# Adding an attention output bias by an accumulating DMA instead of by TensorE, in an adaptive-norm attention and expert kernel

## The edit

The bias matmuls of `project`, the tiles `both`, `gao`, `gaoh` and `gaol` and the operations that filled them are gone. SyncE stores `ga * out_b`, repeated four times in a row, to DRAM scratch. In every step GpSimd issues one DMA that reads the next batch's row for all 128 partitions and adds it to that batch's slice of X in SBUF; `residual` waits for it. In step -1 GpSimd first waits for the stores of the modulation rows.

```diff
-            sp.wait_ge(mc_v, 14)
+            sp.wait_ge(mc_v, 12)
             sp.dma_start(modscr, modr[:, 0:3, :]).then_inc(mc_st, 16)
             sp.dma_start(gbscr, modr[:, 4, :]).then_inc(mc_st, 16)
-            sp.dma_start(gaoscr[0, :, :], gaoh[:, :].bitcast(F32)).then_inc(mc_st, 16)
-            sp.dma_start(gaoscr[1, :, :], gaol[:, :].bitcast(F32)).then_inc(mc_st, 16)
-            sp.wait_ge(mc_st, 64)
+            sp.dma_start(gaoscr.rearrange("b (j d) -> b j d", j=NJ), modr[:, 3:4, :].broadcast_to([B, NJ, D])).then_inc(mc_st, 16)
+            sp.wait_ge(mc_st, 48)
...
-            sp.wait_ge(gao_z, 1)
-            sp.dma_start(gao[0:2, :, :].bitcast(F32), gaoscr).then_inc(gao_ld, 16)
...
                 def project(n):
                     for j in (2 * n, 2 * n + 1):
                         o = ps[2 + n][:, j % 2 * D:(j % 2 + 1) * D]
-                        pe.matmul(o, both[:, :], gao[:, bass.ds(i, 1), :], start=True, stop=False)
                         for k in range(KH):
-                            mm = pe.matmul(o, gT[:, k, j * P:(j + 1) * P], owg[:, k, :], start=False, stop=(k == KH - 1))
+                            mm = pe.matmul(o, gT[:, k, j * P:(j + 1) * P], owg[:, k, :], start=(k == 0), stop=(k == KH - 1))
                     mm.then_inc(o_ps, 1)
...
-                dve.wait_ge(mc_v, 12)
-                dve.tensor_copy(gaoh[:, :], modr[:, 3, :]).then_inc(mc_v, 1)
-                dve.wait_ge(mc_v, 13)
-                dve.tensor_tensor(gaol[:, :], modr[:, 3, :], gaoh[:, :].bitcast(F32), ALU.subtract).then_inc(mc_v, 1)
...
             def residual(i):
+                dve.wait_ge(xb_r, i * 16 + 16)
                 for n in range(2):
...
-            pool.memset(gao[:, :, :].bitcast(F32), 0.0).then_inc(gao_z, 1)
...
+            def add_bias(b):
+
+                wait(pool, xb_r, b * 16)
+                hold(pool, xn_r, b + 1)
+                pool.dma_start(xb(b), gaoscr[bass.ds(b, 1), :].broadcast_to([P, NJ * D]), accum_op=ALU.add).then_inc(xb_r, 16)
+
             def step(i, q):
                 cur, nxt, prv, old, nx2 = has(i), has(i + 1), has(i - 1), has(i - 2), has(i + 2)
+                if isinstance(i, int) and i == -1:
+                    pool.wait_ge(mc_st, 48)
                 if nx2 or prv and nxt:
                     roots(i - 1 if prv else None, i + 2 if nx2 else None, i + 3)
                 if cur:
...
+                if nxt:
+                    add_bias(i + 1)
                 if isinstance(i, int) and i == B - 2:
                     scatter(i - 2, q, 0, SPLIT)
```

More of the change, by code:

```diff
@@ L117, in adaln_moe_kernel @@
         modscr = nc.dram_tensor("modscr", [B, 3 * D], F32, kind="Internal").ap()
-        gaoscr = nc.dram_tensor("gaoscr", [2, B, D], F32, kind="Internal").ap()
+        gaoscr = nc.dram_tensor("gaoscr", [B, NJ * D], F32, kind="Internal").ap()
         gbscr = nc.dram_tensor("gbscr", [B, D], F32, kind="Internal").ap()
@@ L164, in adaln_moe_kernel @@
         modr = sb("modr", [B, 5, D], stack=att)
[L165 to L168, removed]
         modb = [sb(f"modb{q}", [P, 3, D], stack=att) for q in range(2)]
@@ L239, in adaln_moe_kernel @@
         gv_l, gv_r = sem("gv_l"), sem("gv_r")
-        gao_z, gao_ld, o_ps, x1_r, x1_st = (sem(n) for n in ("gao_z", "gao_ld", "o_ps", "x1_r", "x1_st"))
+        xb_r, o_ps, x1_r, x1_st = (sem(n) for n in ("xb_r", "o_ps", "x1_r", "x1_st"))
         ln2_l, bn2, xn2_r, md_l, h2_r = (sem(n) for n in ("ln2_l", "bn2", "xn2_r", "md_l", "h2_r"))
@@ L554, in step @@
                     pe.wait_ge(owg_r, i + 1)
-                    if isinstance(i, int) and i == 0:
-                        pe.wait_ge(gao_ld, 16)
                     project(0)
@@ L887, in _ @@
             dve.tensor_copy(trib[:, :], C[:, CW["before"][0]:CW["before"][0] + 2 * P]).then_inc(ini, 1)
-            dve.memset(both[:, :].bitcast(F32), 0.0).then_inc(ini, 1)
+            dve.tensor_copy(tokf[:, :], c("token")).then_inc(ini, 1)
             dve.wait_ge(ini, 2)
-            dve.tensor_copy(both[0:2, :], c("ones")[0:2, :])
-            dve.tensor_copy(tokf[:, :], c("token")).then_inc(ini, 1)
-            dve.wait_ge(ini, 3)
             dve.wait_ge(scat, 16)
```

## What the kernel has to compute

```python
mod = (silu(c) @ wmod).reshape(8, 6, 1, -1)
sa, ca, ga, sb, cb, gb = (mod[:, n] for n in range(6))
ga = sign(ga) * maximum(abs(ga), 0.25)           # gb the same
h = layernorm(x) * (1 + ca) + sa
q, k, v = split(h @ Wqkv_w.T + Wqkv_b)           # 32 heads of 8
ctx = group_norm((q @ k.T) @ v)                  # no softmax
x = x + ga * (ctx @ out_w.T + out_b)             # ga * out_b: the bias of the change
h = layernorm(x) * (1 + cb) + sb
x = x + gb * moe_top2(h)                         # silu(h w1) * (h w3), then w2
```

## Where the time went without the edit

| what | before |
|---|---|
| time, median of 3 runs (lowest to highest) | 821.9 us (821.79 to 823.38) |
| the profiled execution's own time | 821.07 us |
| its span | 819.3 us |
| TensorE busy | 784.2 us (96%) |
| VectorE busy | 458.3 us (56%) |
| ScalarE busy | 323.6 us (39%) |
| GpSimd busy | 310.9 us (38%) |
| mean granted clock of TensorE | 0.981 |

### Its profile

How to read it: one execution, slowest core, us unless ns; L and a number is a source line. 1 busy time by engine, 2 the same in 40 slices (tenths; PEclk the granted TensorE clock), 3 DMA queues, 4 the chain that set the end, 5 groups by cost and what they waited for, 6 DMA issues and landing times.

```text
span 819.3 us, 13504 instructions
## 1 busy us (share of the span) xinstructions
PE 784.2 (96%) x4478; PEld 669.9 (82%) x4478; DVE 458.3 (56%) x1100; ACT 323.6 (39%) x529; POOL 310.9 (38%) x318
## 2 busy tenths in 40 slices
PE   5999999997799999999999999999999999999995
PEld 3878878876589889898989889888989889897985
DVE  4767889877665546435643643464365446434341
ACT  3454455544154334414442532363253334423240
POOL 2222556556735052343225052504324062343323
PEclk9999999997699999999999999999999999999998
DMA  9501222223858146243713453355237132232212
GB/s 362 199 10 47 99 98 98 99 105 132 260 139 203 43 72 152 62 84 79 204 37 63 127 119 67 74 153 110 47 73 203 41 51 40 38 59 54 47 32 23
DMA packets 44669, 82.04 MB, mean 100 GB/s; under 512 B 5778, under 2 KB 28634, under 8 KB 44354
## 3 DMA queue, kind: packets, MB, share of 16 engines
q0 software_dynamic: 16576, 26.30, 16.8%
q1 hardware_dynamic: 21124, 36.20, 13.8%
q10 hardware_dynamic: 6912, 18.88, 7.9%
HBM read 55.64 MB, written 26.10 MB: 100 GB/s over the span
## 4 chain that ended last, share of the span: by engine, by line
PE 83%; DVE 7%; issue 3%; POOL 2%; ACT 1%; DMA 1%; DVEq 0%; SPq 0%; POOLq 0%; ACTq 0%
PE ps L597 44%; PE ps L609 21%; PE ps L496 4%; PE ps L581 2%; PE ps L633 2%; PE ps L549 2%; PE ps L486 1%; DVE st L863 1%; PE ps L468 1%; PE ps L456 1%; POOL xg L1252 1%; PE ps L541 1%; PE ps L648 1%; DVE X L1031 1%; DMA rows<-xg 1%
## 5 line engine op out<-in xcount | busy, mean ns | idle before, releaser
L1312 POOL DMA_INDIRECT out<-ysb,rowid x67 | 106.3, 1586 | 321.7 <-DVE ysb L1177 285.1
L597 PE MATMUL ps<-xhi,whi 128*128 128x512 f32 x512 | 160.9, 395 | 0.6 <-issue 0.6
L810 ACT ACTIVATE sg<-ps 128x512 f32<-128x512 f32 x128 | 76.6, 599 | 214.5 <-PE ps L597 214.5
L597 PE MATMUL ps<-xhi,wlo 128*128 128x512 f32 x512 | 161.1, 396 | 0.0
L597 PE MATMUL ps<-xlo,whi 128*128 128x512 f32 x512 | 160.7, 395 | 0.0
L1160 DVE TENSOR_TENSOR hf<-ps,sg 128x512 f32<-128x512 f32 x128 | 88.6, 692 | 123.0 <-ACT sg L810 123.0
L609 PE MATMUL ps<-whi,hhi 128*128 128x256 f32 x512 | 144.7, 283 | 0.0
L609 PE MATMUL ps<-wlo,hhi 128*128 128x256 f32 x512 | 143.6, 280 | 0.0
L609 PE MATMUL ps<-whi,hlo 128*128 128x256 f32 x512 | 143.4, 280 | 0.0
L1149 DVE TENSOR_TENSOR hlo<-hf,hhi 128x512 fp32r<-128x512 f32 x128 | 88.5, 691 | 69.9 <-ACT hhi L789 69.9
L597 PEld LDWEIGHTS ps<-xlo,whi 128*128 128x128 f32 x512 | 96.1, 188 | 23.6
(11 more groups left out here) (190 smaller groups left out, 941.8 us busy)
## 6 DMA issues: line engine op xcount, KB each, us to landing
raw<-we ACTq DMA_DIRECT2D x48, 384.0 KB, 4.1
rows<-xg SPq DMA_DIRECT2D x20, 512.0 KB, 3.8
raw<-we SPq DMA_DIRECT2D x16, 384.0 KB, 5.9
xg<-padt SPq DMA_DIRECT2D x8, 532.0 KB, 7.2
out<-X SPq DMA_DIRECT2D x8, 512.0 KB, 4.4
modb<-modscr SPq DMA_DIRECT2D x8, 384.0 KB, 3.9
X<-x SPq DMA_DIRECT2D x1, 2560.0 KB, 18.4
X<-x SPq DMA_DIRECT2D x3, 512.0 KB, 11.6
```

The costliest lines, as they stand in the source:

```text
L597: mm = pe.matmul(ps[f % 2 * 2 + n_][:, :], a[:, at:at + P], b_[:, k, :], start=(k == 0 and a is hi and b_ is xhi), stop=(k == KH - 1 and b ...
L810: act.activation(sg[:, f % 2, :], ps[f % 2 * 2][:, :], ACT.Silu).then_inc(sg_r, 1)
L1312: pool.indirect_dma_start(out, bass.IndirectOffsetOnAxis(ap=rowid[:, t:t + 1], axis=0), ysb[:, t, :], None, bounds_check=B * S - 1, oob_is ...
```

## Timing with the edit

New time over old: 1.0118, so slower.

With the change the kernel takes 831.99 us (median of 4 runs, 830.83 to 833.21) against 821.85 us: the ratio is 1.0118, with a 95% interval of 1.0101 to 1.0135, so it is slower by about 10 us.

A forecast was written before the change was run, and what follows sets the result against it. The prediction took TensorE's own work to pace attention steps 0 and 1, with VectorE pacing some later steps. It summed 821.9 + 6.2 (gap) - 3 (removed matmuls) = 825 us, 8 in 10 between 821.0 and 829.0 us.

The forecast's parts named there:

- The chain through the wait: At the attention stage's start, GpSimd's wait for stores delays roots, normalising, query eviction and third key tile: 6.2 us, never regained.
- The gap: TensorE stands about 6.2 us before the third key tile, with stores complete at 26.1 us and first eviction near 30.8 us.
- The clock behind the gap: On TensorE after the new gap, a lower clock would make the time worse; no size was given.
- The removed matmuls: In the attention stage, 32 bias matmuls at 0.12 us each save at most 3.8 us; 3 us was counted.
- The accumulating DMA: Issued one whole step before the residual waits for it, while GpSimd idles before its scatters; counted as nothing.

## Afterwards

### Why the prediction had the cause right and the size wrong

The main cause of the 10 us: in its first step GpSimd waits for the stores of the modulation rows before it computes the roots of batch 1, and TensorE then stands 7.25 us for queries that ScalarE evicts late. With that wait alone moved behind the roots the changed kernel took 821.87 us (ratio 1.0001 to the kernel before); with the wait alone added to the kernel before, that one took 832.05 us.

- **The chain through the wait, forecast as the cost: right.** Wait, roots, normalising of batch 1, eviction of the queries, third key tile: each link is in the trace, in this order. That nothing gives the late start back was right too: VectorE's residual, which ends a step, was 11.0 us late in batch 0 and in batch 7 as well.
- **The gap, put at 6.2 us: 1 us short.** I let the stores end at 26.1 us, 0.6 us earlier than before, because one store and two vector operations are gone. But the remaining bias store, which repeats each row four times, took 0.89 us to issue where the others took 0.28 to 0.37 us. From the first store's issue to the load behind them it took 2.39 us before (24.33 to 26.72) and 3.34 us after (25.13 to 28.47): fewer stores, but more time. That took back what the prediction had credited; with the wait moved behind the roots, where x landed as early as before, the load was issued at 26.94 us. That the repeating makes the store slow was not tested.
- **The clock behind the gap, named but priced at nothing: the first large miss.** The granted clock fell from 1.00 to 0.51, and the 12 matmuls of the key projection behind it took 5.43 instead of 2.74 us. With the gap filled by 30 matmuls that nothing uses, the clock stayed at 1.00 and the kernel took 829.76 us, 2.2 us less. The Trainium skill says in "TensorE: Matmul & The Clock Gate", Part 1, What's actually happening: "the default state is throttled, and activity releases the throttle." The trace agrees: 0.51 on the matmuls behind 7.25 us of standing, 1.00 behind the filled gap.
- **The removed matmuls, counted as 3 us: the second large miss.** 0.12 us for each of 32 was the right price on TensorE (a batch's other 16 records took 3.47 us in a row, 0.46 us less than with the four bias matmuls), but the count took nearly every step to be paced by TensorE. In the step from 107.2 to 128.3 us before the change, 56% of the chain of waits lies on VectorE and 25% on TensorE. With the matmuls left out and nothing in their place the kernel took 819.65 us, 2.0 us less (1.2 to 2.7); 0.88 us of it was won by batch 1. In the changed kernel itself only about 0.5 us of the gain was left at the last residual.
- **The accumulating DMA, counted as nothing: right for its issue, wrong for its wait.** GpSimd's issue of 1.00 us falls into idle time. But the residual's wait for the DMA stands in VectorE's stream, and in the four steps that run in a loop it goes with 0.16 us between two operations that lay 0.13 us apart without it. With the DMAs in and the early wait out of the way the kernel took 821.87 us, as before, so the gain of 2 us was gone; about 0.5 us of that lies outside the span and is unexplained.

The sum as measured in the traces: 7.25 us for the gap, 2.69 us for the clock, less 0.5 us left of the matmuls' gain, and 0.6 us at the entry to the expert stage, whose cause stays open: about 10 us, where the prediction had 6.2 - 3.

### What to carry to other kernels

A wait at the head of an engine's step holds back everything behind it in program order, not only what needs it; put it right in front of its consumer. When a forecast contains a gap on TensorE, price the matmuls behind it at the low clock as well, from rows of the same trace. Work moved off one engine comes back as a wait on another: ask whether the engine that gets the wait is the one that paces the step. A wait whose value is computed from a loop's counter can cost time there although it has long been satisfied.

### What the runs showed of the hardware that was not expected

- A semaphore wait that had long been satisfied went with 0.16 us more of VectorE's time in each of four steps in a loop, where its value was worked out in a register (0.29 against 0.13 us between two operations). In the batch behind the loop, with a constant value, the same wait cost nothing that shows (0.11 us with and without it).
- An accumulating DMA of 512 KB into SBUF landed 4.9 to 6.0 us after its issue in the changed kernel (median 5.0) and 5.0 to 7.2 us with the wait moved (median 5.2), later than the plain store of the same size (4.4 us in the kernel before and in the one with the wait moved).
- The expert stage took 597 us from its first matmul to the end in four of the profiled executions (819.3 - 222.25 in the kernel before), and 598.7 and 599.3 us in two, those of the wait alone and of the filled gap. There the first matmuls of the stage took 1.22 us a pair instead of 0.73, at a granted clock of 0.50 and 0.53 where it was 1.00 in the kernel before and in the changed one. TensorE stands ahead of them for the first rows in every kernel, for 4.78 and 5.69 us in these two and for 3.94 to 4.93 us in the other four, so the length of that wait alone does not say at which clock the stage begins. The stage was 1.5 to 2.5 us longer where it began at the low clock.
